# Who issues six small bias loads in an attention and expert kernel: ScalarE at the start, or SyncE between rows of maxima

### What is the reference?

```python
def reference(x, ctx_2048, g_xattn, g_ffn, Wg, bg, Wgate, bgate, ...):
    # attention: the 256 rows of a sequence are cut into 8 heads of 32 rows
    qk = einsum('bdm,bdn->bmn', qh, kh) / sqrt(32)      # qh from layernorm(x), kh = vh from ctx
    x = x + tanh(g_xattn[0]) * einsum('bmn,bcn->bcm', softmax(qk), vh)
    # experts: 6 routed ones and a shared one, on xf = layernorm(x)
    g = einsum('td,ndh->tnh', xf, Wgate) + bgate
    u = einsum('td,ndh->tnh', xf, Wup) + bup
    eo = einsum('tnh,nhd->tnd', silu(g) * u, Wdown) + bdown
    share = silu(xf @ Ws_up + bs_up) @ Ws_down + bs_down
    x = x + tanh(g_ffn[0]) * (einsum('tnd,tn->td', eo, w) + share)   # w: routing weights
```

### Which lines change?

The six loads of `bgate`, `bup`, `bs_up`, `bdown` and `bs_down` (twice) leave SyncE's sequence, where they stood at heads 2, 2, 3, 4, 5 and 6, and are issued by ScalarE ahead of everything else that it does. The other four small loads stay. Sizes, destinations and the semaphore stay too.

```diff
--- before.py
+++ after.py
@@ -416,18 +416,6 @@
-                elif n == 2:
-                    sp.dma_start(bias_rows[0:NRC, :], bgate.rearrange("n (c p) -> (n c) p", p=P)).then_inc(ld_small, 16)
-                elif n == 3:
-                    sp.dma_start(bias_rows[NRC:2 * NRC, :], bup.rearrange("n (c p) -> (n c) p", p=P))\
-                        .then_inc(ld_small, 16)
-                elif n == 4:
-                    sp.dma_start(bias_rows[2 * NRC:NBIAS, :], bs_up.rearrange("(c p) -> c p", p=P)).then_inc(ld_small, 16)
-                elif n == 5:
-                    sp.dma_start(bd_raw[0:NR, :], bdown).then_inc(ld_small, 16)
-                elif n < 8:
-                    sp.dma_start(bd_raw[NR + n - 6:NR + n - 5, :], bs_down.rearrange("(a n) -> a n", a=1))\
-                        .then_inc(ld_small, 16)
@@ -438,7 +426,7 @@
-                for n in range(N_SMALL):
+                for n in (0, 1, 8, 9):
@@ -578,6 +566,13 @@
         @block.scalar
         def _(act):
+            act.dma_start(bias_rows[0:NRC, :], bgate.rearrange("n (c p) -> (n c) p", p=P)).then_inc(ld_small, 16)
+            act.dma_start(bias_rows[NRC:2 * NRC, :], bup.rearrange("n (c p) -> (n c) p", p=P)).then_inc(ld_small, 16)
+            act.dma_start(bias_rows[2 * NRC:NBIAS, :], bs_up.rearrange("(c p) -> c p", p=P)).then_inc(ld_small, 16)
+            act.dma_start(bd_raw[0:NR, :], bdown).then_inc(ld_small, 16)
+            for r in range(2):
+                act.dma_start(bd_raw[NR + r:NR + r + 1, :], bs_down.rearrange("(a n) -> a n", a=1)).then_inc(ld_small, 16)
+
             ev = 0
```

### What did one profiled run look like?

How to read it: one execution, slowest core, us unless ns; L and a number is a source line. 1 busy time by engine, 2 the same in 40 slices (tenths; PEclk the granted TensorE clock), 3 DMA queues, 4 the chain that set the end, 5 groups by cost and what they waited for, 6 DMA issues and landing times.

```text
span 217.2 us, 3023 instructions; the slowest of 8 cores (215.0 to 217.2 us)
## 1 busy us (share of the span) xinstructions
PE 207.4 (95%) x1018; PEld 148.4 (68%) x1018; DVE 111.1 (51%) x208; ACT 104.0 (48%) x181; POOL 141.6 (65%) x135
## 2 busy tenths in 40 slices
PE   7788889999999989999999999999999999999993
PEld 2455534564575433979788888888888888888882
DVE  3798763695696522825972944413413413413405
ACT  4896936786686683764723432323323323323000
POOL 5398986875978978365488597477477477477010
PEclk9999969999999999999999999999999999999999
DMA  6455564855753339999942010010030010000005
GB/s 141 115 139 106 122 174 79 169 135 118 157 109 118 97 101 299 313 312 271 301 151 40 13 48 3 0 48 0 0 51 0 0 48 0 0 3 0 0 0 193
DMA packets 17890, 21.60 MB, mean 99 GB/s; under 512 B 4354, under 2 KB 10526, under 8 KB 17876
## 3 DMA queue, kind: packets, MB, share of 16 engines
q1 hardware_dynamic: 17876, 21.41, 37.5%
HBM read 14.99 MB, written 1.06 MB: 74 GB/s over the span
## 4 chain that ended last, share of the span: by engine, by line
PE 79%; DVE 6%; DMA 5%; POOL 4%; issue 2%; SPq 2%; ACT 1%; ACTq 0%; POOLq 0%
PE ps_s L879 8%; PE ps_s L880 7%; PE ps_s L881 7%; PE ps_t L879 6%; PE ps_t L880 6%; PE ps_t L881 6%; PE ps_v L964 6%; PE ps_s L941 5%; PE ps_t L952 5%; PE ps_d L977 3%; DVE negmax L762 3%; DMA arena<-negmax 2%; DMA arena<-arena 2%; PE ps_v L881 2%; PE ps_v L880 2%
## 5 line engine op out<-in xcount | busy, mean ns | idle before, releaser
L762 DVE TENSOR_REDUCE negmax<-ps_s 128x1 fp32r<-128x512 f32 x64 | 41.1, 685 | 15.9 <-PE ps_s L941 15.6
L570 POOL TENSOR_TENSOR arena<-probs,arena 128x512 fp32r<-128x512 f32 x30 | 39.1, 1306 | 14.0 <-ACT arena L689 14.0
L689 ACT ACTIVATE arena<-probs 128x512 fp32r<-128x512 f32 x30 | 18.9, 632 | 55.6 <-PE ps_s L881 33.0
L643 ACT ACTIVATE probs<-ps_t 128x512 f32<-128x512 f32 x64 | 35.8, 597 | 10.5 <-PE ps_t L952 9.8
L575 POOL TENSOR_TENSOR arena<-hv,arena 128x512 fp32r<-128x512 f32 x16 | 21.0, 1313 | 25.5 <-DVE arena L866 25.5
L941 PE MATMUL ps_s<-arena 96*128 96x512 f32 x64 | 30.1, 489 | 3.5 <-DMA arena<-arena 1.2
L952 PE MATMUL ps_t<-arena 97*128 97x512 f32 x64 | 27.7, 448 | 1.0 <-ACT probs L643 0.6
L941 PEld LDWEIGHTS ps_s<-arena 96*128 96x128 f32 x64 | 19.5, 310 | 13.4 <-issue 6.3
L879 PE MATMUL ps_t<-xt,arena 128*128 128x512 f32 (+1 forms) x64 | 23.5, 367 | 0.1
L548 POOL TENSOR_TENSOR sdn_raw<-probs 128x512 f32<-128x512 f32 x16 | 20.4, 1278 | 4.7 <-ACT probs L643 4.6
L879 PE MATMUL ps_s<-xt,arena 128*128 128x512 f32 (+1 forms) x64 | 23.4, 366 | 0.1
(11 more groups left out here) (170 smaller groups left out, 376.8 us busy)
## 6 DMA issues: line engine op xcount, KB each, us to landing
arena<-arena SPq DMA_DIRECT2D x12, 256.0 KB, 3.9
probs<-in_L_ffn_Wgate SPq DMA_DIRECT2D x5, 512.0 KB, 10.4
probs<-in_L_ffn_Wup SPq DMA_DIRECT2D x5, 512.0 KB, 10.8
probs<-in_L_ffn_Wdown SPq DMA_DIRECT2D x5, 512.0 KB, 11.9
arena<-arena SPq DMA_DIRECT2D x12, 128.0 KB, 4.0
wb<-w_rows SPq DMA_DIRECT2D x5, 256.0 KB, 3.8
xa<-in_x SPq DMA_DIRECT2D x4, 256.0 KB, 3.3
ct<-in_ctx SPq DMA_DIRECT2D x4, 256.0 KB, 3.7
```

Of the source, the lines that this page charges most:

```text
L570: gp.tensor_tensor(shaped(w_slot(u)[:, 1, :], src), src, shaped(w_slot(u)[:, 0, :], src).bitcast(F32), ALU.subtract).then_inc(wlo_rdy, 1)
L643: nc.scalar.activation(probs[:, g % 2, h % HG, c, :], ps_t[c % 2][:], ACT.Exp).then_inc(t_free, 1)
L762: v.tensor_reduce(negmax[:, h % HG, c:c + 1], ps_s[(h * NC + c) % NS][:], axis=AX.X, op=ALU.max, negate=True).then_inc(nm_rdy, 1)
```

### How fast was the old version?

| what | value |
|---|---|
| median of 3 runs | 219.93 us |
| the profiled execution's own time | 218.99 us |
| its span on the slowest core | 217.2 us |
| spans of the 8 cores | 215.0 to 217.2 us |
| TensorE busy with matmuls | 207.4 us (95%) |
| VectorE, ScalarE, GpSimd busy | 111.1, 104.0, 141.6 us |
| share of the chain that ended last: TensorE, transfers, SyncE's queue | 79%, 5%, 2% |
| TensorE's longest wait for a transfer in the first 62 us | 1.2 us, for a restack |

### What happened to the run time?

New time over old: 0.9953, so close to no change.

| | before | after |
|---|---|---|
| median of 21 runs each | 220.04 us | 219.33 us |
| lowest to highest | 219.48 to 221.63 us | 218.50 to 220.19 us |
| ratio of after to before, 95% interval | | 0.9953, 0.9934 to 0.9973 |
| the profiled execution's own time, its span | 218.99, 217.2 us | 219.42, 217.6 us |
| TensorE, VectorE, ScalarE, GpSimd busy | 207.4, 111.1, 104.0, 141.6 us | 206.6, 111.3, 103.5, 141.5 us |

By the ratio the kernel became 0.47% faster (by the two medians 0.3%), where 0.4% slower was forecast; 219.33 us lies just under the range. The one execution that was profiled after is not faster than the one of before, so the two traces show mechanisms and the 21 runs show the time. Of the runs before, 9 of 21 lie between 220.94 and 221.63 us, with a gap under them; after, none is over 220.19 us.

What follows compares the result with a forecast made beforehand. The prediction took the chain of waits through ScalarE to limit the start and saw little gain in SyncE's queue between 18 and 36 us. Sum: 219.9 + 1.0 - 0.2 = 220.7 us, range 219.4 to 222.2 us.

Steps and rivals of the forecast that it cites:

- The six issues delay ScalarE's first copy by 1.0 us: Kernel start: table load 1.28 us plus six issues 3.16 us put ScalarE's first copy at 5.17 us, 1.0 us later.
- Most of that reaches the end: From the start onward: stacked operands, first scores and maxima hang on that copy, so most of 1.0 us was charged.
- The two loads at 18 and 19 us matter little: SyncE's queue, 18.21 and 18.87 us: they precede a restack TensorE didn't wait for; the chain's restack gains only 0.2 us.
- The four loads from 27 to 36 us bring nothing: SyncE's queue, 27 to 36 us: TensorE runs without notable wait to 61 us, so moving these loads gains nothing.
- The strongest way to the other side: Start and SyncE's queue: issues hide in idle time, TensorE's 1.2 us restack wait goes, giving 218.8 us; no own chance.

### Why was the prediction wrong?

The main cause of the measured 0.47% is in SyncE's queue at heads 2 and 3. The loads of bgate and bdown, 1.0 us of issues, stood in front of a restack (the two transfers that put a later head together). They pushed it up against the next row of maxima, and in these traces an issue right behind a restack is stretched: the row took 1.62 us to issue instead of 0.52, and the next restack, for which TensorE waited up to 1.2 us, came later. Three comparisons show it. With all six loads issued early by SyncE, so without a later start of ScalarE, the slowest of cores 4 to 7 took 1.18 us less than before (0.61 to 1.74). With bgate and bdown put back in their place and only the other four early, it took 0.94 us more than before (0.31 to 1.59), on the same chip, whose cores 0 to 3 are left out for their lower clock. And with only bgate and bdown moved, to a later place on SyncE, the kernel took 0.9960 of the time before (0.9923 to 0.9998, on another chip), about what the whole change gained (0.9953).

Point by point:

- *The six issues delay ScalarE's first copy by 1.0 us.* Nearly right in size, with other parts. The issues took 2.4 us and not 3.16 us, the table load came behind them and ended at 4.54 us, and then the context itself landed late, at 5.44 us on the slowest core. The median of the cores went from 4.45 to 5.13 us, so 0.7 us; two more traces of the change have 5.19 and 4.80 us.
- *Most of that reaches the end.* Not shown. With SyncE's queue filled again by six spare loads and ScalarE's loads kept, the kernel took 0.9976 of the time before (0.9948 to 1.0004), so at most 0.1 us more. With all six loads issued early by SyncE, so without the later start, the slowest of cores 4 to 7 was 0.79 us ahead of the change (-0.06 to 1.65). The two runs lean to opposite sides, and what the later start costs stays open.
- *The two loads at 18 and 19 us matter little, since the restack in the chain had been held by a later row of maxima; 0.2 us.* This is the step that failed, by its size. The restack did stand behind that row, but what held the row was its own issue, stretched by the restack that the two loads had delayed. The issue took 1.62 us on the slowest core, and 0.52 us with the loads gone. Over 88 traced cores the time from the row's maxima to the restack's issue was a median of 2.04 us with the two loads in that place and 1.23 us without, so 0.8 us where 0.2 was given; in the kernel's time, the relief of the queue was worth the 1.18 us named above. The profile showed it: on the slowest core all rows of maxima from 16 to 35 us took 1.1 to 2 us to issue, and those at 40 and 44 us took 0.52 us. The chain named VectorE as what held the row until 21.77 us, where the row's maxima had been done at 20.78 us, and that reading was taken over.
- *Nothing was said of the clock.* On the slowest core the granted clock fell to half for 3.4 us right after TensorE's wait of 1.2 us, so the wait cost more than itself: TensorE was busy 207.4 us before and 206.6 us after. Of 32 traced cores with the two loads in that place, 12 waited 1.1 us or more and 5 of them fell to half clock; of 56 cores without them, none waited over 1.0 us and none fell there. The mean clocks of all runs agree. On cores 4 to 7 of two chips, 60 of 252 executions with the two loads in that place had a mean of 0.992 or less, as one such stretch gives (a longer one at a clock less reduced gives it too), against 7 of 112 in the change, with all six loads early and with only these two late. With all six late, which made a wait further on, it was 7 of 48. In the kernel before, executions of cores 5 and 7 with such a mean took 0.7 to 1.0 us longer than those of the same core without. That the group of runs at 221 us, which vanished with the change, is made of these events is inferred and not shown: the one profiled execution that had the wait and the stretch on its slowest core took 218.99 us, less than any of the 21.
- *The four loads from 27 to 36 us bring nothing.* They brought no gain: issued early by themselves they left the slowest of cores 4 to 7 at +0.94 us (0.31 to 1.59). Why that is slower, and not the same, stays open.
- *The strongest way to the other side.* Faster, at 218.8 us, if the issues hid in ScalarE's idle time and the shorter queue removed TensorE's 1.2 us wait for the restack. The wait did go; the issues did not hide, and the time came out faster nonetheless, at 219.33 us.

The Trainium skill, on the page "DMA: Bandwidth & Descriptors", section "Issuing engines are not separate DMA queues", says that issuing from several engines only saves the time of the sequencer, "which is usually small relative to the DMA itself". The trace agrees that it is the sequencer's time that was saved: the issues of 0.62 and 0.38 us ahead of one restack, and through them 1.1 us of a stretched issue ahead of the next. Here that is not small, as the engine's program order puts it in front of a 4 us transfer that TensorE waits for.

### What carries over to other kernels?

Read the duration of each issue on a DMA queue, and where it stands, not only the sum of those you take away: here the issue right behind a restack took about three times as long, and two small loads ahead of the restack had used up the pause that avoids it. Do not take the chain's word for what held an issue; look up when the work that it waits for was done. Move the loads that stand in front of an urgent transfer to a place where the same queue idles, and look at what comes next there: put in front of a later row, the other loads made a wait of up to 1.5 us. And when the slowest of eight cores is the metric, look at every core's waits, since a wait of about a microsecond on TensorE may be followed by a half-clock stretch on some cores.

### What did the runs show of the hardware that was not expected?

- A row of maxima of 2 KB took 0.52 us to issue 1.4 us behind a restack (transfers of 256 and 128 KB), and 1.62 us when it stood 0.18 us behind one. Behind seven smaller transfers without a pause it took 0.58 us. Late in the stage, a load of bup took 1.65 us right behind a restack, and 0.37 us in the idle start.
- With ScalarE issuing six loads of 30 KB in sum beside SyncE's first four, the first context group landed 4.25 us after its issue instead of 2.94 us (slowest cores; first copy at a median of 5.13 against 4.45 us). Issued by SyncE behind its own four, the same six loads left the first copy at medians of 4.36 and 4.54 us in two traces.
- A TensorE wait of 1.1 to 1.2 us for the restack behind head 3's row was followed by 3.4 us at 1.2 GHz on 5 of 12 cores. Core 1 of the kernel before fell (wait 1.2 us), core 7 with the same wait did not; what decides it was not tried.
